# The second mixing with paired matrix products, a shared output product and copies on two engines

**Profiler page.** The page is one execution under the profiler, slowest core; times in us unless marked ns, Lnnn a source line. Parts: engine busy times, 40 slices in busy tenths (PEclk is TensorE's granted clock), DMA queues, the critical chain, the costliest instruction groups (busy, mean ns, idle before and its releaser), DMA issues. The chain is left out here.

```text
span 287.7 us, 5598 instructions; the slowest of 8 cores (280.7 to 287.7 us)
## 1 busy us (share of the span) xinstructions
PE 255.1 (89%) x2227; PEld 185.6 (65%) x2227; DVE 186.4 (65%) x319; ACT 119.6 (42%) x266; POOL 79.8 (28%) x90
## 2 busy tenths in 40 slices
PE   7898899489999999986898988999999998889386
PEld 2333385389998989963422365987789972845363
DVE  0398558429585959710158799869982137679992
ACT  2543453025444234320463898057255024725341
POOL 3000000757686877540001399120000000000400
PEclk9999966899999999999999999999999569999779
DMA  6999405110111111015000000000000000000011
GB/s 136 312 301 333 147 5 148 36 46 30 46 40 46 40 46 39 28 39 146 1 0 0 2 0 0 5 2 2 2 3 2 2 2 0 3 0 0 0 35 41
DMA packets 8906, 14.86 MB, mean 52 GB/s; under 512 B 1456, under 2 KB 6544, under 8 KB 8880
## 3 DMA queue, kind: packets, MB, share of 16 engines
q1 hardware_dynamic: 6352, 10.95, 13.1%
q0 software_dynamic: 1472, 3.02, 3.4%
q10 hardware_dynamic: 1056, 0.52, 0.7%
HBM read 11.93 MB, written 2.56 MB: 50 GB/s over the span
## 5 line engine op out<-in xcount | busy, mean ns | idle before, releaser
L612 POOL DMA_INDIRECT moe_picked<-moe_rows_dram,moe_token x23 | 26.1, 1133 | 54.3 <-DVE moe_token L702 48.4
L626 POOL DMA_INDIRECT moe_back_dram<-moe_y_rows,moe_dest x23 | 27.0, 1174 | 17.2 <-ACT moe_y_rows L886 13.4
L743 DVE TENSOR_TENSOR moe_h<-moe_b,moe_silu 128x512 f32<-128x512 f32 x23 | 15.7, 683 | 21.5 <-issue 12.7
L1181 PEld LDWEIGHTS l1a_quad<-l1a_q_pair,l1a_k_pair 128*64 128x64 f32 x768 | 23.3, 138 | 5.8 <-issue 2.7
L804 PE MATMUL moe_b<-moe_picked_t,moe_staged 128*128 128x128 f32 x184 | 25.7, 282 | 0.7 <-issue 0.7
L822 PE MATMUL moe_y<-moe_staged_down,moe_h 128*128 128x128 f32 x184 | 24.9, 276 | 1.5 <-issue 1.3
L812 PE MATMUL moe_b<-moe_picked_t,moe_staged 128*128 128x128 f32 x184 | 25.1, 279 | 0.1
L1721 POOL TENSOR_TENSOR ffn_h<-ffn_v,ffn_scale 128x704 f32<-128x704 f32 x2 | 3.3, 1674 | 76.6 <-DVE ffn_v L201 76.6
L1181 PE MATMUL l1a_quad<-l1a_q_pair,l1a_k_pair 128*64 128x32 f32 (+1 forms) x768 | 24.2, 223 | 0.0
L804 PEld LDWEIGHTS moe_b<-moe_picked_t,moe_staged 128*128 128x128 f32 x184 | 23.4, 198 | 1.1 <-issue 1.0
L822 PEld LDWEIGHTS moe_y<-moe_staged_down,moe_h 128*128 128x128 f32 x184 | 22.6, 192 | 2.1 <-issue 2.1
(11 more groups left out here) (272 smaller groups left out, 515.2 us busy)
## 6 DMA issues: line engine op xcount, KB each, us to landing
moe_weights<-in_moe_weights SPq DMA_DIRECT2D x8, 768.0 KB, 13.9
l_wide<-in_l_wide SPq DMA_DIRECT2D x1, 856.5 KB, 18.3
x<-in_x SPq DMA_DIRECT2D x2, 256.0 KB, 4.3
moe_rows_dram<-moe_rows SPq DMA_DIRECT2D x2, 256.0 KB, 2.4
moe_back<-moe_back_dram SPq DMA_DIRECT2D x2, 256.0 KB, 4.6
moe_back<-moe_back_dram ACTq DMA_DIRECT2D x2, 256.0 KB, 6.5
out_x<-x SPq DMA_DIRECT2D x4, 128.0 KB, 1.7
moe_picked<-moe_rows_dram,moe_token POOLq DMA_INDIRECT x23
```

What stands on the lines that cost most here:

```text
L612: pool.indirect_dma_start(out=picked[:, b, :], out_offset=None, in_=rows_dram, in_offset=bass.IndirectOffsetOnAxis(ap=token[:, b:b + 1], a ...
L626: pool.indirect_dma_start(out=back_dram, out_offset=bass.IndirectOffsetOnAxis(ap=dest[:, b:b + 1], axis=0), in_=y_rows[:, b, :], in_offset ...
L743: TT(h[:, b % DEEP, :], b3[b % 2][:], silu[:, b % 2, :], ALU.mult).then_inc(h_ready, 1)
L1181: last = mm(out[own_square, g, :], keys[:, u, g // H, g % H, own_square], queries(g // H, g % H, n), start=True, stop=True)
```

**Starting point.**

- Time, median of 3 (lowest to highest): 290.04 us (286.68 to 290.06)
- Time of the profiled execution: 289.52 us
- Its span on the slowest core (all cores): 287.7 us (280.7 to 287.7)
- TensorE busy: 255.1 us (89%)
- VectorE busy: 186.4 us (65%)
- ScalarE busy: 119.6 us (42%)
- GpSimd busy: 79.8 us (28%)
- Granted TensorE clock, mean of each core: 0.933 to 0.946

**Reference program.**

```python
delta = shifted - x                      # x: layer-normed input, (16, 512, 128)
xl = tanh((x + delta * xp_mu) @ xp_W1.T).reshape(B, T, 5, -1)
x5 = einsum('blnr,hnr->blnh', xl, W2) + x_bias
mur, muw, muk, muv, mug = (x5[:, :, i] for i in range(5))
r = (x + delta * mur) @ r_W.T
w = tanh((x + delta * muw) @ w_A.T) @ w_B.T + w_b
k = (x + delta * muk) @ k_W.T
v = (x + delta * muv) @ v_W.T
g = tanh((x + delta * mug) @ g_A.T) @ g_B.T + g_b
# 4 heads, 128 key features and 32 value features each; w = -exp(w); per token i:
#   o_i = q_i @ (h + bonus * k_i v_i^T);   h = h * exp(w_i) + k_i v_i^T
o = (o - mean(o)) * rsqrt(var(o) + eps) * gn_w + gn_b
x = x + (o * (g * sigmoid(g))) @ o_W.T
```

**Patch.**

- The ranks of decay and gate are made for one sequence on columns 0 to 63 and for the other on columns 64 to 127 of the array, and the products from them use rows 0 to 63 for one sequence and 64 to 127 for the other. The rank is now the sum of two products (of the normed input, and of the scaled difference), so two of five mixes are left out.
- The key-value product takes all 128 tokens of a chunk as rows and half of the key features as columns, with values that are zero outside their own square, 64 wide.
- Value, gate and the share of the gate's bias in the output (its own output product, added to x by GpSimd) are issued among the levels.
- The last product takes the output before it is scaled by the reciprocal deviation; the scaling follows.
- The keys' bonus is moved from VectorE to ScalarE. The turned keys are copied by VectorE (first two chunks) and ScalarE (last two). The step totals are copied by ScalarE.
- Six `keep_warm` products at the levels and two at the end are removed, and one of three at the front.
- The split of the decay's second weights, made during the routed experts, is removed.

```diff
-        xn, delta, low = (front[:, a] for a in range(3))
+        xn, (delta, low) = rstd, (front[:, a] for a in range(2))
...
-        v = sb("v", [P, U, T, P])
-        lowrank_parts = sb("lowrank_parts", [2 * LR, U, N], F32R)
+        v = uk[:, :, :, :, 0:NSQ * DV]
+        low4_rows = [slice(2 * LR - 64, 2 * LR - 32), slice(0, 32)]
...
-        outer_of = lambda u, s, j: outer(u).rearrange("p (x s) -> p x s", s=STEPS)[:, j * DV:(j + 1) * DV, s]
+        outer_of = lambda u, t, j: outer(u).rearrange("p (x s) -> p s x", s=STEPS)[:, NSQ * t:NSQ * (t + 1), j * DV:(j + 1) * DV]
...
             for u in range(U):
+                pool.wait_ge(near_mm[u], 1)
+                nc.gpsimd.memset(v[:, u].rearrange("p t h c -> p (t h) c"), 0.0).then_inc(zeros_and_totals_set[u], 1)
+            for u in range(U):
                 pool.wait_ge(v_mm[u], 1)
-                pool.wait_ge(total_ready[u], H + NL - 1)
                 by_step = step_totals(u).rearrange("p (h v s) -> p h v s", h=H, s=STEPS)
-                nc.gpsimd.memset(by_step[:, :, :, 0], 0.0).then_inc(totals_set[u], 1)
-                nc.gpsimd.tensor_copy(by_step[:, :, :, 1:],
-                                      broadcast(totals[NL][:, u, :, 1:], 2, DV)).then_inc(totals_set[u], 1)
-        FRONT_STEPS, LAST_STEPS = 3, range(NL + 1, NL + 8)
+                nc.gpsimd.memset(by_step[:, :, :, 0], 0.0).then_inc(zeros_and_totals_set[u], 1)
+            for u in range(U):
+                xs = x[:, u * N:(u + 1) * N]
+                pool.wait_ge(q_scaled[U - 1], NL - 1)
+                pool.wait_ge(v_and_share_ready[u], NSQ + 1)
+                TT(xs, share[:, u, :], xs, ALU.add).then_inc(o_step[u], 1)
...
-                elif s == 2:
-                    if u == 0:
-                        keep_warm(nc, B[2], x[:, 0:N], 3)
...
-            def decay_rank(u):
-                pe.wait_ge(mix_ready[u], MIXES.index(1) + 1)
-                mm(bank[u][3][0:LR, :], wA, z(u, 1), start=True, stop=True).then_inc(wA_mm[u], 1)
-            def decay_products(u):
-                pe.wait_ge(wA_ready[u], 1)
+            def decay_rank_of_xn(u):
+                pe.wait_ge(xn_ready[u], 1)
+                mm(bank[u][3][own_rows[u], :], wA, xn[:, u, :], start=True, stop=False)
+            def decay_rank_of_x5(u):
+                pe.wait_ge(x5_taken[u], MIXES.index(1) + 1)
+                mm(bank[u][3][own_rows[u], :], wA, z(u, 1), start=False, stop=True).then_inc(wA_mm[u], 1)
+            def decay_products():
                 for j in range(H):
-                    if j < 3:
-                        pe.wait_ge(x5_taken[u], j + 1)
-                    head = slice(j * DK, (j + 1) * DK)
-                    mm(bank[u][LOWRANK_BANK[j]], l1["rank"][:, head], lowrank[:, u, :], start=True, stop=True).then_inc(wB_mm[u], 1)
+                    for u in range(U):
+                        if j == 0:
+                            pe.wait_ge(wA_ready[u], 1)
+                        if j < 3:
+                            pe.wait_ge(x5_taken[u], j + 1)
+                        else:
+                            pe.wait_ge(low_ready[u], 2)
+                        mm(bank[u][DECAY_BANK[j]], wB[u][:, j * DK:(j + 1) * DK], ranks[own_rows[u], :],
+                           start=True, stop=True).then_inc(wB_mm[u], 1)
...
-            def gate_rank(u):
-                pe.wait_ge(k_first[u], 1)
-                pe.wait_ge(mix_ready[u], 5)
-                mm(bank[u][2][0:LR, :], gA, z(u, 4), start=True, stop=True).then_inc(gA_mm[u], 1)
-            def gate_product(u):
-                pe.wait_ge(v_ready[u], 1)
-                mm(bank[u][3], gB, lowrank[:, u, :], start=True, stop=True).then_inc(gB_mm[u], 1)
+            def gate_ranks():
+                for u in range(U):
+                    pe.wait_ge(merged[u], 1)
+                    mm(bank[u][2][own_rows[u], :], gA, xn[:, u, :], start=True, stop=False)
+                for u in range(U):
+                    mm(bank[u][2][own_rows[u], :], gA, z(u, 4), start=False, stop=True).then_inc(gA_mm[u], 1)
+            def gate_products():
+                for u in range(U):
+                    pe.wait_ge(gA_ready[u], 1)
+                for u in range(U):
+                    mm(bank[u][2], gB[u], ranks[own_rows[u], :], start=True, stop=True).then_inc(gB_mm[u], 1)
             def v_products(u):
-                pe.wait_ge(k_first[u], 2)
+                pe.wait_ge(g_ready[u], 1)
+                pe.wait_ge(mix_ready[u], MIXED.index(3) + 1)
                 for t in range(T):
-                    last = mm(bank[u][3][:, t * C:(t + 1) * C], z(u, 3)[:, t * C:(t + 1) * C], vW, start=True, stop=True)
+                    last = mm(bank[u][2][:, t * C:(t + 1) * C], z(u, 3)[:, t * C:(t + 1) * C], vW, start=True, stop=True)
                 last.then_inc(v_mm[u], 1)
...
                 elif l == 3:
                     pe.wait_ge(merged[u], 2)
-                else:
+                elif l == 4:
                     pe.wait_ge(merged[u], 1)
-                if l > 2:
-                    keep_warm(nc, bank[u][level_bank[l]], x[:, 0:N], 1)
+                elif l == 5:
+                    pe.wait_ge(v_and_share_ready[u], NSQ)
                 if l > 1:
                     pe.wait_ge(k_scaled[u], l - 1)
                     pe.wait_ge(q_scaled[u], l - 1)
...
                 pe.wait_ge(k_scaled[u], NL - 1)
                 pe.wait_ge(merged[u], MASKED)
+                pe.wait_ge(v_and_share_ready[u], NSQ + 1)
...
-                for half in range(NSQ):
-                    if half:
-                        pe.wait_ge(kv_mm[u], 1)
-                    for t in range(T):
-                        for pair in range(H // 2):
-                            for n in range(NSQ):
-                                j = pair + H // 2 * ((n + half) % 2)
-                                own = slice(n * SQ, (n + 1) * SQ)
-                                last = mm(outer_of(u, NSQ * t + n, j), kT[own, u, t, j, :], v[own, u, t, j * DV:(j + 1) * DV],
-                                          start=True, stop=True)
-                    last.then_inc(kv_mm[u], 1)
+                for t in range(T):
+                    for j in range(H):
+                        for half in range(2):
+                            features = slice(half * DK // 2, (half + 1) * DK // 2)
+                            last = mm(outer_of(u, t, j)[features], kT[:, u, t, j, features],
+                                      v[:, u, t, j, :].rearrange("p (n v) -> p n v", n=NSQ), start=True, stop=True)
+                last.then_inc(kv_mm[u], 1)
...
+            def gate_share(u):
+                pe.wait_ge(silu_ready[u], 2)
+                pe.wait_ge(merged[u], 3)
+                mm(bank[u][3], oW, g[:, u, :], start=True, stop=True).then_inc(out_mm[u], 1)
             def output_product(u):
-                if u == 0:
-                    keep_warm(nc, bank[u][0], x[:, 0:N], 2)
                 pe.wait_ge(o_step[u], 2)
-                mm(bank[u][0], oW, o[:, u, :], start=True, stop=True).then_inc(out_mm[u], 1)
+                mm(bank[u][1], oW, o[:, u, :], start=True, stop=True).then_inc(out_mm[u], 1)
             in_order(front_products, range(FRONT_STEPS))
-            for u in range(U):
-                pe.wait_ge(low_ready[u], 2)
-                for m in MIXES[:3]:
-                    x5_product(u, m)
-            for u in range(U):
-                decay_rank(u)
-            for u in range(U):
-                decay_products(u)
+            keep_warm(nc, bank[0][2], x[:, 0:N], 2)
+            decay_rank_of_xn(0)
+            low_product(0)
+            decay_rank_of_xn(1)
+            x5_product(0, MIXES[0])
+            low_product(1)
+            x5_product(0, MIXES[1])
+            x5_product(0, MIXES[2])
+            decay_rank_of_x5(0)
+            for m in MIXES[:3]:
+                x5_product(1, m)
+            decay_rank_of_x5(1)
+            low4_products()
+            decay_products()
             for u in range(U):
                 late_x5(u)
             for u in range(U):
                 r_products(u)
             for u in range(U):
                 k_products(u)
-                gate_rank(u)
             for u in range(U):
                 level_products(u, 1)
             for u in range(U):
                 near_products(u)
-            for u in range(U):
+            level_products(0, 2)
+            gate_ranks()
+            level_products(1, 2)
+            gate_products()
+            for u in range(U):
+                level_products(u, 3)
                 v_products(u)
-            for u in range(U):
-                gate_product(u)
-            for l in range(2, NL):
-                for u in range(U):
-                    level_products(u, l)
+            level_products(0, 4)
+            gate_share(0)
+            level_products(1, 4)
+            level_products(0, 5)
+            gate_share(1)
+            level_products(1, 5)
             for u in range(U):
```

(143 more changed lines are left out.)

104 lines of the change are left out of this document (47 added, 57 removed).

**Predicted.** No single engine was taken to bound the second mixing; from the turned keys on, TensorE alone at half clock. Terms summed to 18.9 us, taken as 16 us for new waits: 274 us, between 267 and 282.

**After the run.** New time over old: 0.9404, so faster.

The changed kernel takes 271.98 us (median of 4) beside 290.05 us for the kernel before on the same chip: the ratio is 0.9404, with a 95% interval of 0.9295 to 0.9512. It is faster by 6%. The ratio is not the quotient of the two medians, as it leaves out those executions, of either kernel, in which some cores ran longer than usual at a lower granted clock.

The account below looks back on a forecast made before the run.

Parts of the forecast that it names:

- Key-value products: Second mixing, after the turned keys: 64 columns on all rows halve the time, 5 us; later state and score products gain 2 us.
- That the new form keeps the clock: Second mixing, key-value products: if the fuller array keeps the clock at 1.0, state and score products behind gain about 2 us.
- Bonus off VectorE and two mixes left out: Second mixing: the keys' bonus, 4.6 us, and two of five mixes leave VectorE; ScalarE has little room, so 4 us.
- Exponents no longer waiting: Second mixing: decay products run side by side, so the eight exponents no longer wait for them, 1.9 us.
- The decay's rank freed from waiting for a mix: Second mixing, decay's rank: it no longer waits for a mix, 1 us.
- Turned keys copied by two engines: Second mixing: eight copies of turned keys, 4.0 us on ScalarE, are shared by two engines, 1.5 us.
- Levels: Second mixing, among the levels: the filling products go, but VectorE is nearly full there, so 1.5 us.
- The end: End of second mixing: scaling and gate's bias leave the path to the last product; about 2 us of ScalarE's idle go.
- the 2.9 us taken off for a new order of waits: Whole sum: 18.9 us taken as 16 us, as some is lost where engines wait for each other in a new order.
- The strongest other side: Levels: without filling products the clock falls to 0.50, stretching some 20 us of products by about as much; ends at 292 us.

**Why the prediction was right, and where its terms were not.**

The prediction was 274 us, from 267 to 282, and 271.98 us was measured. The direction, the size and the largest cause were right; two of its terms were missed. The largest cause is the new form of the key-value products (all 128 rows, 64 columns of features, 64 columns moving, in place of 64 rows, 128 features and 32 columns moving). With the old form put back alone, the second mixing took 89.2 us in place of 81.0, and with the new form alone in the kernel before 91.9 in place of 98.7; in the stretch from the last level scaling to the output copied, where it acts, it gives 7.6 to 7.8 us of the 17.7 us that the mixing lost (medians of the eight cores). The other 10 us come from smaller moves. The parts:

- Key-value products, said to save 5 us of work and 2 us by a clock that holds: 7.7 us measured. The two parts were mis-sized against each other. At full clock the shorter work is worth 3.7 us (each group 2.08 us; with all of them issued twice 3.95 us). The other 4.1 us are put down to the clock: with the old form it fell to 0.50, for 10.2 us on most cores and 13.7 us on the slowest, and there the second group took 7.32 us where the first had taken 4.02. The prediction took half of 11.2 us as work, but those 11.2 us were already stretched by the half clock, and it gave the clock's return to the products behind alone.
- That the new form keeps the clock, which the prediction put as an if, came true: with the old form TensorE's records were busy for 3.93 of 4 us when the clock fell, and with the new form, issued twice so that it lasted as long, the clock stayed at 1.00. The Trainium skill, "TensorE: Matmul & The Clock Gate", section "What's actually happening", says that the gate follows how busy the array has been recently. If the busy time of the records is taken for that, the clock would have stayed; here the measurement decides. These runs don't tell which part of the old form lost the clock, nor whether it would have without the turns of the keys right ahead of it.
- Weight loads may help the new form too: its 128 rows by 64 columns load in 138 ns. The Trainium skill, "TensorE: Matmul & The Clock Gate", section "LDWEIGHTS (loading the stationary operand)", has the load's time set by columns and not by rows; the trace agrees, with 186 ns for 64 rows by 128 columns, 183 ns for 32 by 128 and 188 ns for 128 by 128. The turns of the keys are the exception, with 141 ns for 128 by 128.
- Bonus off VectorE and two mixes left out, said to be 4 us: 4.6 us from the end of the exponents to the first level scaling. With the bonus alone put back on VectorE that stretch was 2.2 us longer, so the bonus is about half and the other 2.4 us remain for the rest, the mixes among it, which were not tried alone. The prediction counted VectorE, ScalarE and TensorE as the full engines here, but the row that it read has GpSimd busy for 8.00 of 8 us. That engine is what limits the gain: in the changed kernel VectorE waits 1.3 us for GpSimd's totals ahead of the first level scaling, and its first four scalings, which then run beside them, took 0.8 us more than with the bonus back on VectorE. The bonus off VectorE also keeps TensorE fed: with it put back TensorE waited 2.0 us there, and the clock fell to 0.50 on six of eight cores.
- Exponents no longer waiting, said to be 1.9 us: 2.2 us (6.90 to 4.69).
- The decay's rank freed from waiting for a mix, said to be 1 us: missed. The first exponent comes 0.7 us later than before. The rank's tanh of the second sequence still starts 11.6 us after the normed input (before: 11.9), and ScalarE now runs the two tanh of the last 32 low rows, 1.2 us, between it and the exponents.
- Turned keys copied by two engines, said to be 1.5 us: missed, as far as is seen; it was not tried alone. In the kernel before with the new key-value products alone, all copies on ScalarE, the stretch is 10.47 us; in the changed kernel, with two engines, 10.55. The copies of one sequence ran beside the turns of the other already: the key-value products start 3.6 us after the first turn in the kernel before and 3.7 us in the changed one.
- Levels, said to be 1.5 us since VectorE was nearly full: 2.5 us (33.99 to 31.48), with hardly a gap left between VectorE's operations. The reason was half wrong. TensorE bound the levels as well, and with the six filling products put back alone they took 5.4 us more.
- The end, said to be 2 us: 1.5 us (8.28 to 6.80), of which a part was given back, a price that the prediction left out. TensorE now idles for 2.3 us before the last network (1.0 us in the kernel before), and on five of eight cores the clock fell there; the network took 1.1 us longer in the median of this profile. In five profiles without filling products at the end this befell 17 of 40 cores, and the network took 0.6 us more in the mean. With two filling products behind the last output product it befell none, and the network took 43.2 to 43.4 us on every core.

The terms came to 18.9 us; the measured ones are 17.7 - 1.1 = 16.6 us in the medians of the stretches. On the slowest core, where the half clock had lasted longest, they are 19.05 - 0.96 = 18.1 us. That 16 us was near is in part luck: the rank, the turned keys, the end and the last network fell short by 4.8 us together, the other terms gave 2.5 us more than said, and the 2.9 us taken off for a new order of waits belonged to no term. The strongest other side, a clock that falls during the levels for lack of filling products, did not come: it was 1.00 there with them and without. (Its sum was off: 20 us on top of 274 is 294 and not 292.)

**What to carry to other kernels.**

When the granted clock falls in a stretch where TensorE's records are busy, look at the form of its products and not only for idle time. Padding with zeros so that all rows take part can pay twice, in work and in clock, for this stretch and for the unchanged products behind it. Count every engine that is full in a stretch, GpSimd too. Before an engine is relieved, ask what its freed queue will wait for or collide with: here one of the moves gave nothing that is seen and one gave half. And filling products are best judged one place at a time: six among the levels were pure cost here, while two behind the last output product, where TensorE idles, were worth 0.6 us in the mean. A fall of the clock that comes on some cores only, as this one, is counted over several profiles before it is given a price.

**What was not expected of the hardware.**

- The same 64 records of products took 4.02 us and 7.32 us one after the other, with TensorE's records busy for 3.93 of 4 us: the granted clock went from 1.00 to 0.50, on all 16 cores of the two kernels with 64-row key-value products, 2.9 to 5.9 us after their start, and stayed there for 10.2 to 17.1 us. A run of 128-row products of the same length kept it at 1.00.
- A short idle time of TensorE can cost more than itself. A wait of 2.0 us at the first level, seen with the keys' bonus put back on VectorE, came with a clock of 0.50 for 3.4 us or more on six of eight cores, and a wait of 2.3 us ahead of the last network on five of eight; on the other cores the same wait left the clock at 1.00.
- GpSimd's and VectorE's products of two tensors slow each other: GpSimd's totals of 128x64 elements took 1269 ns in the changed kernel, where VectorE's level scalings run beside them, and 334 ns with the bonus on VectorE there; VectorE's first scaling took 1.61 and 1.26 us. The Trainium skill, "GPSIMD Engine Reference", section "1. Specifications", says that the two share their SBUF interfaces and contend where VectorE has two inputs in SBUF, which agrees.
